# A typed graph layer: ScalarE weighs the last chunk of a block, and the softmax weights move from PSUM to SBUF

### What is the reference?

```python
Q = (enh @ Wq + bq).reshape(N, H, D)          # H = 4 heads, D = 64
K = (enh @ Wk + bk).reshape(N, H, D)
V = (enh @ Wv + bv).reshape(N, H, D)
rel = rel_w[edge_relations]
mod_k = K[src] + 0.2 * rel[:, None, :]
scores = jnp.einsum('ehd,ehd->eh', Q[dst], mod_k) / D ** 0.5
seg_max = jax.ops.segment_max(scores, dst, num_segments=N)
ex = jnp.exp(scores - seg_max[dst])
denom = jax.ops.segment_sum(ex, dst, num_segments=N)
w = ex / denom[dst]
agg = jax.ops.segment_sum(w[:, :, None] * V[src], dst, num_segments=N)
msgs = jnp.where(deg[:, None, None] > 0, agg, V)
out = msgs.reshape(N, H * D) @ Wo + bo
x = out + node_features
return layernorm(x) * gamma + beta
```

### Which lines change?

In the typed layer the normalised weights are written to a new SBUF tile, `even`, in place of PSUM. VectorE weighs all chunks of a block's last round but the last one. That one ScalarE weighs, in 16 activations (four slots times four heads, 128 x 64 each) with the weight as their scale, after it has copied the relation rows of the next round. The count of weighed chunks starts one higher, and the last of the 16 activations also waits for VectorE's part. Earlier rounds of a block and the other two layers keep the weights in PSUM.

```diff
+        even = sb("even", [P, (W + 1) * 4])
...
+            evened = even[:] if typed else exw
...
                         dve.wait_ge(s["norm"], b + 1)
-                        view = exw.rearrange("p (s h) -> p s h", h=H)
-                        nc.vector.tensor_tensor(view, view, rz[:, 0:H].unsqueeze(1).broadcast_to([P, W + 1, H]),
+                        nc.vector.tensor_tensor(evened.rearrange("p (s h) -> p s h", h=H),
+                                                exw.rearrange("p (s h) -> p s h", h=H),
+                                                rz[:, 0:H].unsqueeze(1).broadcast_to([P, W + 1, H]),
                                                 ALU.mult).then_inc(s["evened"], 1)
...
-                    def weigh(k, chunk0, filled):
+                    def weigh(k, filled, by):
 
                         with dve.Fori(0, filled) as c:
                             at = chunk_of(k, c, 1).rearrange("p s (h d) -> p s h d", h=H)
-                            wt = exw[:, bass.ds(c * (CH * H), CH * H)].rearrange("p (s h) -> p s h", h=H)
+                            wt = by[:, bass.ds(c * (CH * H), CH * H)].rearrange("p (s h) -> p s h", h=H)
...
                         if exists(b):
-                            weigh(k, chunk0, filled)
-
+                            if typed:
+                                with dve.If(filled > 1):
+                                    weigh(k, filled - 1, evened)
+                                    dve.nop()
+                            else:
+                                weigh(k, filled, evened)
+
+                    if typed:
+                        dve.sem_inc(s["weighted"], 1)
...
+                    def weigh_last(b, k, chunk0, filled):
+                        act.wait_ge(s["evened"], b + 1)
+                        settle(act)
+                        at = chunks[:, one((k % 2) * CPS + (filled - 1)), :, D:2 * D]
+                        for slot in range(CH):
+                            for head in range(H):
+                                if (slot, head) == (CH - 1, H - 1):
+                                    act.wait_ge(s["weighted"], chunk0 + filled)
+                                    settle(act)
+                                part = at[:, :, slot, head * DH:(head + 1) * DH].rearrange("p a d -> p (a d)")
+                                ins = nc.scalar.activation(part, part, ACT.Copy, scale=even[:, bass.ds(
+                                    (filled - 1) * (CH * H) + (slot * H + head), 1)])
+                        ins.then_inc(s["weighted"], 1)
...
                             take_relations(next_round(k))
+                        if exists(b):
+                            weigh_last(b, k, counts[1] + counts[2] * CPS, filled)
                         if exists(b - 1):
                             turn_out(b - 1)
...
-                            pe.wait_ge(s["weighted"], chunk0 + c + 1)
+                            pe.wait_ge(s["weighted"], chunk0 + c + (2 if typed else 1))
```

More of the change, by code:

```diff
@@ L1384, in sum_weights, with scale_sums @@
                         return nc.vector.tensor_reduce(zrun[:, 0:H], exw.rearrange("p (s h) -> p h s", h=H), AX_X, ALU.add)
-                    def scale_sums():
+                    def scale_sums(by):
                         nc.vector.tensor_tensor(
                             acc_scaled[:].rearrange("p (h d) -> p h d", h=H), acc[:].rearrange("p (h d) -> p h d", h=H),
-                            exw[:, W * H:].unsqueeze(2).broadcast_to([P, H, DH]), ALU.mult).then_inc(s["scaled"], 1)
+                            by[:, W * H:].unsqueeze(2).broadcast_to([P, H, DH]), ALU.mult).then_inc(s["scaled"], 1)
                     def add_weights(step):
@@ L1404, in rescale @@
                         dve.wait_ge(s["acc"], k + 1)
-                        scale_sums()
+                        scale_sums(exw)
                         step(add_weights(step))
@@ L1416, in even_out @@
                         dve.wait_ge(s["acc"], k + 1)
-                        scale_sums()
-                    def weigh(k, chunk0, filled):
+                        scale_sums(evened)
+                    def weigh(k, filled, by):
                         with dve.Fori(0, filled) as c:
                             at = chunk_of(k, c, 1).rearrange("p s (h d) -> p s h d", h=H)
-                            wt = exw[:, bass.ds(c * (CH * H), CH * H)].rearrange("p (s h) -> p s h", h=H)
+                            wt = by[:, bass.ds(c * (CH * H), CH * H)].rearrange("p (s h) -> p s h", h=H)
                             nc.vector.tensor_tensor(at, at, wt.unsqueeze(3).broadcast_to([P, CH, H, DH]),
@@ L1539, in whole @@
                                 settle(dve)
-                                weigh(k, chunk0, filled)
+                                weigh(k, filled, exw)
                                 dve.reg_add(extras, extras, 6)
```

### What does the profiler show before the change?

The page is one execution under the profiler, slowest core; times in us unless marked ns, Lnnn a source line. Parts: engine busy times, 40 slices in busy tenths (PEclk is TensorE's granted clock), DMA queues, the critical chain, the costliest instruction groups (busy, mean ns, idle before and its releaser), DMA issues. The chain is left out here.

```text
span 4547.7 us, 95748 instructions
## 1 busy us (share of the span) xinstructions
PE 3557.0 (78%) x17569; PEld 2668.3 (59%) x17570; DVE 3511.5 (77%) x5264; ACT 1932.0 (42%) x4404; POOL 2957.9 (65%) x2969
## 2 busy tenths in 40 slices
PE   8876478788889999597788889999666666667776
PEld 6533256566667777365666667777455455545554
DVE  6743178778888888377788888886688899989996
ACT  3453244334445454253334445555453334434443
POOL 0045067777777776366777777774576777777774
PEclk9887689889999999798889999999787777888887
DMA  3363577777778887577777778785666666666664
GB/s 117 150 190 100 118 215 220 219 232 242 237 237 239 244 243 218 157 216 208 237 243 240 241 241 249 249 249 153 184 196 181 196 205 208 204 202 208 209 210 123
DMA packets 384173, 935.62 MB, mean 206 GB/s; under 512 B 143750, under 2 KB 156256, under 8 KB 384106
## 3 DMA queue, kind: packets, MB, share of 16 engines
q0 software_dynamic: 232080, 751.31, 56.1%
q1 hardware_dynamic: 151708, 182.79, 12.2%
q10 hardware_dynamic: 320, 0.84, 0.1%
HBM read 791.63 MB, written 143.30 MB: 206 GB/s over the span
## 5 line engine op out<-in xcount | busy, mean ns | idle before, releaser
L1255 POOL DMA_INDIRECT kv<-kv_dram,idx x2616 | 2584.7, 988 | 876.5 <-issue 731.9
L1863 PE MATMUL ps_acc<-kv,ident 128*128 x5232 | 1310.6, 414 | 11.7 <-DVE kv L1424 9.7
L1863 PEld LDWEIGHTS ps_acc<-kv,ident 128*128 128x128 f32 x5232 | 1107.1, 213 | 220.9 <-issue 39.9
L1319 DVE TENSOR_TENSOR kv<-kv,ps_q 128x1024 f32 x654 | 786.6, 1215 | 256.8 <-DMA kv<-kv_dram,idx 220.8
L1324 DVE TENSOR_REDUCE sc<-kv 128x32 f32 (+2 forms) x654 | 784.7, 1212 | 14.7 <-DVE kv L1319 13.1
L1424 DVE TENSOR_TENSOR kv<-kv,ps_q x654 | 753.7, 1216 | 26.8 <-issue 16.6
L1632 ACT COPY agg<-ps_acc 128x256 f32<-128x256 f32 x147 | 54.8, 373 | 1087.5 <-PE ps_acc L1866 728.8
L477 PE MATMUL ps_t<-ident,xna 128*128 128x128 f32 x392 | 105.1, 360 | 521.5 <-ACT xna L1709 478.5
L477 PEld LDWEIGHTS ps_t<-ident,xna 128*128 128x128 f32 x392 | 49.7, 167 | 582.2 <-ACT xna L1709 531.6
L1927 PE MATMUL ps_big<-xnaT,w_ffn 128*128 128x128 f32 x3136 | 374.3, 278 | 2.8 <-ACT xnaT L1697 2.8
L1927 PEld LDWEIGHTS ps_big<-xnaT,w_ffn 128*128 128x128 f32 x3136 | 358.1, 192 | 14.7 <-issue 3.5
(11 more groups left out here) (229 smaller groups left out, 4780.9 us busy)
## 6 DMA issues: line engine op xcount, KB each, us to landing
rec_dram<-rec_out SPq DMA_DIRECT2D x98, 512.0 KB, 4.2
rec_in<-rec_dram SPq DMA_DIRECT2D x98, 512.0 KB
kv<-kv_dram,idx POOLq DMA_INDIRECT x2616, 3.8
rec_by_node<-rec_in SPq DMA_DIRECT2D x49, 512.0 KB
windows<-kv SPq DMA_DIRECT2D x49, 384.0 KB
kv_dram<-rec_in SPq DMA_DIRECT2D x49, 256.0 KB
rec_out<-in_x SPq DMA_DIRECT2D x48, 128.0 KB
w_ffn<-in_L_gnn_w SPq DMA_DIRECT2D x4, 1024.0 KB, 6.5
```

The lines of the kernel that those rows point to most:

```text
L1255: pool.indirect_dma_start(kv[:, u * W + slot, :], None, kv_dram[l], bass.IndirectOffsetOnAxis(ap=idx[:, u, slot:slot + 1], axis=0)).then_i ...
L1319: nc.vector.tensor_tensor(at, at, q, ALU.mult).then_inc(s["mul"], 1)
L1863: mm = nc.tensor.matmul(ps_acc[:, 0:D], ident[:], at[:, :, slot, :].rearrange("p a d -> p (a d)"), start=False, stop=False, skip_group_che ...
```

### What were the times without the change?

| quantity | before |
|---|---|
| median of 3 runs | 4561.92 us (4555.02 to 4564.5) |
| profiled execution | 4549.8 us, span 4547.7 us |
| TensorE busy | 3557.0 us (78%) |
| VectorE busy | 3511.5 us (77%) |
| GpSimd busy | 2957.9 us (65%) |
| ScalarE busy | 1932.0 us (42%) |
| typed layer, first and last addition of relation rows | 3214.6 us and 4504.2 us after the start |

### What was predicted before the run?

VectorE and GpSimd were both taken to bound the typed layer. Stretched gathers, 148 weighings at 0.6 us, add 89 us; GpSimd's 17.9 us of waiting absorbs some, leaving about 70 us: 4632 us, range 4570 to 4700.

### Faster or slower?

New time over old: 1.0114, so slower.

The kernel after takes 4612.69 us as the median of six runs (4609.42 to 4616.48); the kernel before, run beside it, 4561.0 us. The ratio is 1.0114, with a 95% interval of 1.0101 to 1.0127: slower by about 52 us. The profiled execution took 4609.27 us, its span is 4607.2 us.

What follows compares the result with a forecast made beforehand.

Steps and rivals of the forecast that it cites:

- What decides is where the weights lie: Typed layer: weighings with weights in SBUF would stretch GpSimd's gathers as additions do, 0.44 us each, 65 us over 148.
- GpSimd has no slack to absorb it: Typed layer: GpSimd waited only 17.9 us for TensorE's buffers, absorbing some of 89 us, so the layer grows about 70 us.
- The price of one weighing: VectorE's 148 remaining weighings in the typed layer, back to back, cost GpSimd an estimated 0.6 us each, 89 us.
- ScalarE's part is hidden: Typed layer: 16 scaled copies, 3 to 6 us, fall where ScalarE otherwise waits for the sums, so most is hidden.
- VectorE's saving of 45 us: Typed layer: one weighing less per block, 1.155 us, over about 39 blocks saves 45 us of VectorE's time.
- its rival, a gain to 4535 us: Typed layer: stretching belongs to the relation rows, VectorE's saving counts, kernel ends near 4535 us; chance of faster 0.16.

### Why was the prediction right, and which terms were off?

**What decides is where the weights lie: right, and the main cause.** The prediction said that weighings with two SBUF inputs would stretch GpSimd's gathers. With the move of the weights to SBUF alone, and VectorE weighing everything, the kernel took 4624.31 us against 4552.68 us beside it, 72 us more. With ScalarE's 16 activations kept and VectorE's weights back in PSUM it took 4544.76 us, 8 us less. So the loss is that of the operand's place, and not of the work given to ScalarE. In the timeline after the change a gather that begins inside a weighing takes up to 1.97 us and ends 0.82 us after a weighing's end; with the weights in PSUM it takes 0.95 us. The Trainium skill, page "SBUF — State Buffer", section "SBUF: two separate sides", says that a VectorE instruction with two SBUF inputs and a GpSimd instruction that reads SBUF exclude each other through a shared port pair, for the whole of the instruction that came first. For the gather the traces agree: it goes on when the operation ends, 0.82 us before its own end. For VectorE they do not: 95 of the 140 weighings from SBUF began while a gather ran, and they took 1.22 us as the others did.

**GpSimd has no slack to absorb it: right in kind, but the sum still took off too much.** The forecast subtracted all of the 17.9 us that GpSimd waited for TensorE's buffers in the last 1,150 us. After the change 13.5 us of it is still there, and GpSimd's idle time before gathers is 244.2 us in all, against 244.3. Between the two profiled executions the span grew by 59.5 us (52 us between the medians; the profiled execution of before, 4549.8 us, lies below its median). GpSimd's gathers grew by 67.0 us, its stores of finished rows became 4.5 us shorter, and the waits before these 2.8 us shorter: together 59.6 us. So the whole growth stands in the length of the gathers, and none of it in new waits of GpSimd. VectorE's waits for gathers grew from 34.2 to 117.4 us, and to 107.8 us with the move of the weights alone, where VectorE had been relieved of nothing: it waits because the gathers come late.

**The price of one weighing: the term that was too large.** The prediction took 0.6 us for each of 148 weighings, 89 us, because they run back to back. Measured are 62 us over the 140 weighings from SBUF after 3400 us, 0.44 us each, as much as each of the additions cost before the change (83 us over 187). A run of such operations does not hold a gather until the run ends: a gather gets through where one operation ends, even though the next begins at once. The 1.97 us of a stretched gather and the 0.30 us before the next one are as long as two weighings at their spacing of 1.14 us, which fits that about every second weighing stretched a gather (80 for 140). The 4 us behind the short multiplication of the running sum `acc`, which also reads its weight from SBUF now, were not in the sum. A price that was too high and a slack that was too large partly cancelled: the kernel grew by 52 us where about 70 were forecast, to 4612.69 us and not 4632.

**ScalarE's part is hidden: right.** The 16 activations take 3.93 us in a block, within the 3 to 6 us forecast. Over the stretch they add 157.9 us to ScalarE, whose waiting for the sums falls from 266.7 to 119.8 us; TensorE waited for them 6.3 us in all.

**VectorE's saving of 45 us: too large, by a step that the prediction did not have.** The sum of the forecast gave this saving no worth; only its rival, a gain to 4535 us, used it. One weighing less saves 1.155 us of VectorE, but the pause ahead of the next block's first addition grew, in blocks of four chunks, from 0.36 to 0.88 us. This is that addition before, and then after, with the pause ahead of it in brackets:

```profile
4260.58 1.23 DVE L1311 TENSOR_TENSOR kv<-kv,w_ffn  x1 [0.36 <-issue]
```

```profile
4302.18 1.22 DVE L1313 TENSOR_TENSOR kv<-kv,w_ffn  x1 [0.88 <-issue]
```

The trace puts the pause down to no other engine. It goes with the number of weighings just before it: five or six leave none, four leave 0.37 us before the change and 0.27 after it, three leave 0.89 us (medians after 3400 us). That a shorter loop no longer hides VectorE's own bookkeeping would fit this, but is not shown. With VectorE's weights back in PSUM the pause is still there (0.85 us) and one instruction of 0.26 us is added, so about 0.4 us a block is left, some 16 us over 40 blocks. That kernel gained 8 us; how much of them is this saving is not shown.

### What carries over to other kernels?

Before an operand moves from PSUM to SBUF, look at whether the VectorE instruction that reads it has its other input in SBUF as well, and whether GpSimd issues gathers beside it: the cost is then in GpSimd's rows, not in VectorE's, whose instruction keeps its length. The place to see it is a timeline with both engines, where a stretched gather ends at a fixed distance after a VectorE instruction. Where two engines are both nearly full, relieving one of them gains nothing if that makes the other slower: here it cost 52 us.

### What was not expected of the hardware?

The distance is very steady: before the change, after it, and with the query row in SBUF, every gather of over 1 us after 3400 us (117, 244 and 208 of them) ended 0.81 to 0.85 us after the end of a VectorE instruction with two SBUF inputs. VectorE hardly notices: its weighings took 1.22 us with their weights in SBUF as with their weights in PSUM. And the cost of such instructions does not simply add up. Weighings with their weights in SBUF cost 0.41 to 0.44 us each. Products with the query in SBUF cost 0.58 us each, but the additions beside them then cost 17 us where they cost 83, so that the move of the query added only 46 us to the gathers.
